# One program for Mamba and FFN: overlaid buffers, an early first group, another prologue and a stacked selection

**Trace summary.** One profiled execution on the slowest core, in us unless ns is written; L12 is line 12 of the kernel. 1 busy time (PEld: TensorE's weight loads), 2 busy tenths in 40 slices (PEclk: granted clock), 3 DMA queues, 4 the chain that ended last, 5 costly groups with the idle time before them and its releaser, 6 DMA issues. The chain is left out here.

```text
span 3188.6 us, 51709 instructions
## 1 busy us (share of the span) xinstructions
PE 2900.4 (91%) x17184; PEld 2302.7 (72%) x17184; DVE 2572.2 (81%) x3608; ACT 2033.6 (64%) x3312; POOL 2008.5 (63%) x2069
## 2 busy tenths in 40 slices
PE   5799998999999999989998639999999999999998
PEld 2677777777777777777777528888888888888886
DVE  0899999999999999999999747777777777777765
ACT  4788887888888788878886434444444444444443
POOL 3787888788878887887886414444444444444444
PEclk8999999999999999999999969999999999999999
DMA  1134233433333233334323510000000000000000
GB/s 38 36 75 85 59 74 73 87 67 70 77 78 70 65 87 67 72 75 87 64 57 80 138 33 14 20 19 18 18 19 18 19 20 20 20 21 21 27 14 20
DMA packets 67298, 161.38 MB, mean 51 GB/s; under 512 B 4128, under 2 KB 53536, under 8 KB 54240
## 3 DMA queue, kind: packets, MB, share of 16 engines
q0 software_dynamic: 13824, 100.67, 16.0%
q1 hardware_dynamic: 53216, 57.41, 5.4%
HBM read 40.62 MB, written 16.78 MB: 18 GB/s over the span
## 5 line engine op out<-in xcount | busy, mean ns | idle before, releaser
L648 DVE TENSOR_TENSOR_SCAN stage<-stage,bx_ps 128x512 f32<-128x512 f32 x1024 | 1219.6, 1209 | 151.9 <-PE bx_ps L682 104.6
L1128 POOL TENSOR_TENSOR stage<-stage 128x512 f32<-128x512 f32 x256 | 336.4, 1314 | 730.7 <-DVE stage L1402 440.8
L374 POOL TENSOR_SCALAR stage<-u_t,bc 128x512 f32<-128x512 f32 x1024 | 715.2, 794 | 103.0 <-PE bx_ps L682 101.5
L682 PE MATMUL ht_ps<-ident,stage 128*128 128x128 f32 x4096 | 625.2, 275 | 93.0 <-DVE y_acc L634 66.0
L520 ACT ACTIVATE stage<-delta,a_neg 128x512 f32<-128x512 f32 x1024 | 699.1, 718 | 13.9 <-DVE stage L648 13.7
L682 PEld LDWEIGHTS bx_ps<-ident,stage 128*128 128x128 f32 x4096 | 487.9, 142 | 259.0 <-issue 153.5
L682 PE MATMUL bx_ps<-ident,stage 128*128 128x128 f32 x4096 | 624.3, 275 | 31.9 <-POOL stage L374 31.9
L682 PEld LDWEIGHTS ht_ps<-ident,stage 128*128 128x128 f32 x4096 | 461.7, 141 | 145.2 <-DVE stage L648 92.8
L1408 DVE TENSOR_TENSOR f_a_parts<-stage,f_a_parts 128x512 fp32r<-128x512 f32 x256 | 245.9, 961 | 222.5 <-ACT f_a_parts L1209 222.4
L634 DVE SCALAR_TENSOR_TENSOR y_acc<-ht_ps,bc,y_acc 128x512 f32<-128x512 f32 x512 | 372.0, 727 | 0.9 <-PE ht_ps L682 0.9
L538 ACT ACTIVATE part<-ht_ps,bc 128x512 f32<-128x512 f32 x384 | 262.4, 683 | 124.1 <-PE ht_ps L682 124.0
(11 more groups left out here) (160 smaller groups left out, 4562.5 us busy)
## 6 DMA issues: line engine op xcount, KB each, us to landing
part_sum<-part POOLq DMA_DIRECT2D x96, 1024.0 KB, 7.0
stage<-x_between SPq DMA_DIRECT2D x32, 512.0 KB, 4.3
xs<-in_x SPq DMA_DIRECT2D x16, 512.0 KB, 8.2
xr<-in_x SPq DMA_DIRECT2D x16, 512.0 KB, 3.8
x_between<-xr SPq DMA_DIRECT2D x16, 512.0 KB, 2.9
out<-stage SPq DMA_DIRECT2D x16, 512.0 KB, 2.9
w_in<-in_w_in SPq DMA_DIRECT2D x1, 1024.0 KB, 5.8
stage<-in_w_gate SPq DMA_DIRECT2D x1, 1024.0 KB, 8.2
```

Of the source, the lines that this page charges most:

```text
L374: nc.gpsimd.tensor_scalar(v[:, n % 2, j], u_t[:, par, j], bc[:, par, j, n:n + 1], 1.0, ALU.mult, ALU.mult).then_inc(v_ready, 1)
L648: nc.vector.tensor_tensor_scan(h[:, n % 2, i], da[:, n % 2, i], bx_ps[i][:, :], 0.0, ALU.mult, ALU.add).then_inc(scan_done, 1)
L682: last = nc.tensor.transpose(out[:, i * P:(i + 1) * P], b, ident[:, :])
L1128: nc.gpsimd.tensor_tensor(aw[:, k], a[:, k], rw_all[:, par, k], ALU.mult).then_inc(aw_step, 1)
```

**Timings so far.**

| what | before |
|---|---|
| time, median of 3 | 3194.44 us |
| profiled execution, its own time / span | 3190.37 us / 3188.6 us |
| busy TensorE, VectorE, ScalarE, GpSimd | 91%, 81%, 64%, 63% of the span |
| VectorE in 200 to 1900 us | 1556.98 of 1700 us |
| TensorE in 2200 to 3100 us | 897.77 of 900 us |
| granted clock there | 0.98 and 1.00 |

**Reference program.**

```python
# Mamba: d_inner 512, 16 states, dt_rank 64, 4 taps
xc, z = jnp.split(x @ W_in.T, 2, axis=-1)
xc = silu(depthwise_causal_conv(xc, conv_w) + conv_b)
dBC = xc @ W_x.T
delta = softplus(dBC[..., :64] @ W_dt.T + b_dt)
Bm, Cm = dBC[..., 64:80], dBC[..., 80:]
deltaA = jnp.exp(delta[..., None] * -jnp.exp(A_log))
BX = delta[..., None] * Bm[:, :, None, :] * xc[..., None]
hs = scan(deltaA, BX)              # h[t] = deltaA[t] * h[t-1] + BX[t]
y = jnp.einsum('bldn,bln->bld', hs, Cm) + Dp * xc
out = y * silu(z) @ W_out.T

# FFN: 8 experts, top 2, 1024 hidden, LoRA rank 16, SCALE 2
probs = softmax(x @ gate_w.T)
vals, idx = top_k(probs, 2);  rw = vals / vals.sum(-1, keepdims=True)
weight = zeros((N, E)).at[arange(N)[:, None], idx].add(rw)
d1 = einsum('enr,efr->enf', einsum('nd,erd->enr', x, A1), B1) * SCALE    # d3 alike
act = silu((x @ w_gate.T)[None] + d1) * ((x @ w_up.T)[None] + d3)
out = einsum('ne,enf->nf', weight, act) @ w_down.T
out = out + einsum('ne,enr,edr->nd', weight, einsum('enf,erf->enr', act, A2), B2) * SCALE
# the block as a whole
x = x + layernorm(mamba(layernorm(x)));  x = x + layernorm(ffn(layernorm(x)))
```

**Modification.**

- The two phases become one block: each engine runs the Mamba program and then the FFN program without a barrier between. FFN buffers lie at the addresses of Mamba buffers; waits on Mamba's semaphores guard each first use.
- In the last sequence, where no next one is prepared, each engine runs pieces of the FFN's `prep(0)` at the positions of `PREP_EARLY`; the FFN weights are loaded when the buffer under them is free, and split there or right behind the last unit.
- Prologue: VectorE normalises sequences 0 and 1, convolves sequence 0 straight from PSUM, and computes its `delta` and `u`; the gate projection of sequence 0 follows the convolution.
- Selection: the high and low parts of `select_t` are stacked in the partitions (64 rows in place of two tiles of 32), so that the products with `half` and `expand[2:4]` take one matmul instead of two.
- Some positions in the Mamba loop are moved.

The core of the diff (indentation left out where a block moved):

```diff
-    XN_COPY, IN_COPY = ((4, 5), 1)
+    XN_COPY, IN_COPY = ((2, 3), 1)
-    X_IN, Z_IN = ((10, 13, 16, 20), (49, 52, 56, 58))
-    OUT = (18, 19, 22, 23, 25, 26, 27, 28)
+    X_IN, Z_IN = ((10, 13, 16, 20), (49, 52, 56, 59))
+    OUT = (18, 19, 22, 24, 26, 27, 28, 29)
-    BC_IN = (37, 39, 40, 42)
-    U_FLIP = (45, 48, 51, 54)
+    BC_IN = (38, 40, 41, 43)
+    U_FLIP = (45, 47, 51, 54)
-    RSTD, RSTD2 = (46, 39)
+    RSTD, RSTD2 = (48, 40)
-    DELTA = (43, 46, 49, 52)
-    STATS, NORM = ((30, 33, 35, 37), (53, 55, 57, 62))
-    STATS2 = (27, 28, 31, 35)
+    DELTA = (45, 48, 51, 57)
+    STATS, NORM = ((28, 31, 33, 35), (53, 55, 57, 62))
+    STATS2 = (27, 28, 31, 36)
...
 # VectorE, prologue
+    def normalise(s):
+        dve.wait_ge(rstd_done, s + 1)
+        for j in range(TT):
+            nc.vector.tensor_scalar(xs[:, j], xs[:, j], mv[:, j, 0:1], rstd[:, j:j + 1],
+                                    ALU.subtract, ALU.mult).then_inc(xn_done, 1)
+    def first_conv(c):
+        dve.wait_ge(tap_ready, c + 1)
+        for back in range(1, TAPS):
+            if back > 1:
+                dve.wait_ge(conv_step, (TAPS - 1) * c + back - 1)
+            nc.vector.scalar_tensor_tensor(xc[:, 0, c, back:T], side[:, x_bank(0, c), 0:T - back],
+                                           conv_w[:, c, TAPS - 1 - back:TAPS - back], xc[:, 0, c, back:T],
+                                           ALU.mult, ALU.add).then_inc(conv_step, 1)
...
+    for q in range(PIECES):
+        norm(0, q)
+    normalise(0)
...
+    for c in range(DC):
+        first_conv(c)
     for q in range(PIECES):
         norm(1, q)
+    normalise(1)
+    for c in range(DC):
+        first_delta(c)
...
 # VectorE, behind the last unit
-    for q in range(PIECES):
+    for q in range(Y1[-1] + 1):
         tail(SEQS - 1, 1, q)
+    early(101)
+    for name in FIRST_SPLIT:
+        split(name)
+    early(103)
+    for q in range(Y1[-1] + 1, PIECES):
+        tail(SEQS - 1, 1, q)
+        if q == STATS2[1] + 1:
+            for name in LAST_SPLIT:
+                split(name)
+    run()
...
 # TensorE
+                    else:
+                        early(DC * n + i)
...
+    side_free()
     for q in range(PIECES):
         tail(SEQS - 1, 1, q)
+    run()
...
 # FFN
+    PREP_EARLY = (28, 30, 32, 34, 36, 38, 43, 45, 49, 51, 53, 55, 57, 59, 61, 63)
+    NORM_EARLY = ((18, 21, 99), (101, 102, 103))
...
+    def early(q):
+        for s in range(2):
+            if q in NORM_EARLY[s]:
+                norm(s, (4, 5, NORM)[NORM_EARLY[s].index(q)])
+        if q in PREP_EARLY:
+            prep(0, 0, PREP_EARLY.index(q))
...
-                    for part in range(2):
-                        last = mm(side[:, :], half[:, k], select_t[:, part], part == 0, part == 1)
-                    last.then_inc(rw_done, 1)
+                mm(side_of(s)[:, :], half[:, k], select_t[:, :], True, True).then_inc(rw_done, 1)
...
-                        for part in range(2):
-                            last = mm(side[:, :], expand[:, 2 + k], select_t[:, part], part == 0, part == 1)
-                        last.then_inc(mask_done, 1)
+                    mm(side_of(m + 1)[:, :], expand[:, 2 + k], select_t[:, :], True, True).then_inc(mask_done, 1)
```

More of the change, by code:

```diff
@@ new lines, in mamba_phase @@
+    d_skip = sb("d_skip", [P, DC])
+    w_out = sb("w_out", [P, DC, DM])
+    xs = sb("xs", [P, TT, DM])
+    stats = sb("stats", [P, TT, 6])
+    mv = sb("mv", [P, TT, 2])
+    lnv = sb("lnv", [P, TT])
+    rstd = sb("rstd", [P, TT])
+    xn_t = sb("xn_t", [P, MC, T])
+    tap = sb("tap", [P, 2, TAPS - 1, T])
+    xc_zs = sb("xc_zs", [P, 2, 2, DC, T])
+    xc, zs = xc_zs[:, :, 0], xc_zs[:, :, 1]
+    dt_raw = sb("dt_raw", [DTR, T])
+    bc = sb("bc", [P, 2, TT, 2 * NS])
+    delta = sb("delta", [P, 2, DC, T])
@@ new lines, in mamba_phase @@
+    u_t = sb("u_t", [P, 2, TT, DI])
+    v = sb("v", [P, 2, TT, DI])
+    da = sb("da", [P, 2, DC, T])
+    h = sb("h", [P, 2, DC, T])
+    y_acc = sb("y_acc", [P, TT, DI])
+    part = sb("part", [P, 2, TT, DI])
+    part_sum = sb("part_sum", [P, TT, DI])
+    o = sb("o", [P, TT, DM])
+    stats2 = sb("stats2", [P, TT, 6])
+    mv2 = sb("mv2", [P, TT, 2])
+    lnv2 = sb("lnv2", [P, TT])
+    rstd2 = sb("rstd2", [P, TT])
+    xr = sb("xr", [P, TT, DM])
+    work_a = sb("work_a", [P, DC, T])
+    work_b = sb("work_b", [P, DC, T])
@@ new lines, in mamba_phase @@
+    y1, sp_abs = work_a, work_a
+    g, sp_relu, u = work_b, work_b, work_b
+    bx_ps = [ctx.enter_context(nc.psum_tensor(f"bx_ps{i}", [P, 512], F32)) for i in range(DC)]
+    ht_both = ctx.enter_context(nc.psum_tensor("ht_ps", [P, 2, 512], F32))
+    ht_ps = [ht_both[:, i] for i in range(2)]
+    side = ctx.enter_context(nc.psum_tensor("side", [P, 2, 512], F32))
+    loaded = sem("loaded")
+    a_exp = sem("a_exp")
+    setup = sem("setup")
+    ident_ready = sem("ident_ready")
+    xs_loaded = sem("xs_loaded")
@@ new lines, in mamba_phase @@
+    dve_passed = sem("dve_passed")
+    pool_passed = sem("pool_passed")
+    st_done = sem("st_done")
+    mv_done = sem("mv_done")
+    rstd_done = sem("rstd_done")
+    xn_done = sem("xn_done")
+    xn_tp = sem("xn_tp")
+    xn_t_ready = sem("xn_t_ready")
+    xin_done = sem("xin_done")
+    zin_done = sem("zin_done")
+    tap_step = sem("tap_step")
+    tap_ready = sem("tap_ready")
+    conv_step = sem("conv_step")
+    z_raw_ready = sem("z_raw_ready")
+    xc_ready = sem("xc_ready")
+    zs_ready = sem("zs_ready")
@@ new lines, in mamba_phase @@
+    dtr_done = sem("dtr_done")
+    bc_done = sem("bc_done")
+    dt_raw_ready = sem("dt_raw_ready")
+    bc_ready = sem("bc_ready")
+    dt_done = sem("dt_done")
+    abs_ready = sem("abs_ready")
+    relu_ready = sem("relu_ready")
+    exp_ready = sem("exp_ready")
+    ln_ready = sem("ln_ready")
+    delta_ready = sem("delta_ready")
+    u_ready = sem("u_ready")
+    u_tp = sem("u_tp")
+    u_t_ready = sem("u_t_ready")
+    v_ready = sem("v_ready")
+    bx_done = sem("bx_done")
+    da_ready = sem("da_ready")
@@ new lines, in mamba_phase @@
+    scan_done = sem("scan_done")
+    ht_done = sem("ht_done")
+    y_done = sem("y_done")
+    part_ready = sem("part_ready")
+    part_added = sem("part_added")
+    acc_tp = sem("acc_tp")
+    y1_done = sem("y1_done")
+    g_done = sem("g_done")
+    oproj_done = sem("oproj_done")
+    o_ready = sem("o_ready")
+    st2_done = sem("st2_done")
+    mv2_done = sem("mv2_done")
+    lnv2_done = sem("lnv2_done")
+    lnv_done = sem("lnv_done")
+    rstd2_done = sem("rstd2_done")
+    yn_done = sem("yn_done")
@@ new lines, in x_bank, with z_at, x_taken, sync @@
+    def x_bank(s, c):
+        return c % 2 if s == 0 else 0
+    def z_at(s, c):
+        return Z_IN[c] if s > 0 else X_IN[-1] + MC * (c + 1)
+    def x_taken(s, c):
+        return DC * s + max(0, c - 1 if s == 0 else c)
+    def sync(sp, ffn):
+        sp.dma_start(xs[:, :, :], x_v[0]).then_inc(xs_loaded, 16)
+        for dst, src in LOADS:
+            sp.dma_start(dst, src).then_inc(loaded, 16)
+        sp.wait_ge(xn_tp, MC)
+        sp.dma_start(xs[:, :, :], x_v[1]).then_inc(xs_loaded, 16)
+        def main(m, par, edge):
+            first, last = edge == 0, edge == SEQS - 1
+            ahead = edge in (None, 0, 1)
+            if ahead:
+                sp.wait_ge(xn_tp, MC * (m + 2))
+                sp.dma_start(xs[:, :, :], row(x_v, m + 2)).then_inc(xs_loaded, 16)
+            if edge not in (0, 1):
+                sp.wait_ge(x2_ready, m - 1)
+                sp.dma_start(row(x2_v, m - 2), xr[:, :, :]).then_inc(x2_stored, 16)
+                sp.wait_ge(x2_stored, 16 * (m - 1))
+            if not first:
+                sp.dma_start(xr[:, :, :], row(x_v, m - 1)).then_inc(xr_loaded, 16)
+        over_tiles(SEQS, main)
+        begin, run = ffn(sp)
+        begin()
+        sp.wait_ge(x2_ready, SEQS - 1)
+        sp.dma_start(x2_v[SEQS - 2], xr[:, :, :]).then_inc(x2_stored, 16)
+        sp.wait_ge(x2_stored, 16 * (SEQS - 1))
+        sp.dma_start(xr[:, :, :], x_v[SEQS - 1]).then_inc(xr_loaded, 16)
+        sp.wait_ge(x2_ready, SEQS)
+        sp.dma_start(x2_v[SEQS - 1], xr[:, :, :]).then_inc(x2_stored, 16)
+        sp.wait_ge(x2_stored, 16 * SEQS)
+        run()
@@ new lines, in tensor, with mm, onto, flip @@
+    def tensor(pe):
+        def mm(out_, lhs, rhs, start, stop):
+            return nc.tensor.matmul(out_, lhs, rhs, start=start, stop=stop)
+        def onto(out_, lhs, rhs, start=False):
+            return nc.tensor.matmul(out_, lhs, rhs, start=start, stop=True, skip_group_check=True)
+        def flip(out_, blocks):
+            for i, b in enumerate(blocks):
+                last = nc.tensor.transpose(out_[:, i * P:(i + 1) * P], b, ident[:, :])
+            return last
+        def prep(s, par, q):
+            if q in FLIP:
+                k = FLIP.index(q)
+                pe.wait_ge(xn_done, TT * (s + 1))
+                if s == 0:
+                    pe.wait_ge(mamba["y1_done"], DC * (SEQS - 1))
```

(156 more changed lines are left out.)

2466 lines of the change are left out of this document (1167 added, 1299 removed).

**Effect.** Faster: a run takes 1.7% less time than it did.

The kernel takes 3140.20 us (median of 4 runs, 3138.79 to 3143.50) against 3194.51 us before (4 runs): the ratio is 0.983, 95% interval 0.981 to 0.984. The profiled execution took 3139.97 us, its span is 3137.8 us, 50.9 us less than the span before.

The account below looks back on a forecast made before the run. Stretches bound differently: GpSimd's work at the start, serial work at the handover, TensorE in the FFN; VectorE nearly full in the loop. Terms of -24, -50, -15 and -7 sum to -96 us, giving 3098 us, range 3055 to 3140.

Parts of the forecast that it names:

- Start: Before the Mamba loop: VectorE takes over GpSimd's convolution and other work, so the loop starts near 60 us; minus 24 us.
- Handover: Between Mamba's last output projection and first FFN matmul: 62 us go, 12 us return in the last sequence; minus 50 us.
- FFN: In the FFN on TensorE: each of 16 groups drops four matmuls of about 0.23 us; minus 15 us.
- Mamba loop: In the Mamba loop: moved positions of some pieces remove waits on VectorE; minus 7 us, the least certain term.
- strongest rival: In the Mamba loop: new positions delay the scan's input 7 us per sequence, 112 in all; about 3205 us; slower 0.04.

**Why the prediction was right in direction and too large.**

**The main cause of the measured 54 us: two phases that no longer wait for each other, and a shorter prologue; 20 of what these gave went to moved positions in the Mamba loop.** By stages, the first scan comes 19.4 us earlier; the last sequence and the stretch from its last scan to the first FFN matmul, together, are 35.8 us shorter; the FFN is 14.0 us shorter; and the 15 sequences ahead of the last one are 18.4 us longer. With the old positions put back, and all else of the change kept, the kernel took 3120.0 us instead of 3140.2; with only the new positions, the kernel before took 3216.0 us instead of 3196.4. So the rest of the change is worth about 75 us. Of the 45 us that lie between the forecast of 96 and the 50.9 us of the two profiles, 25 are the loop, 14 the handover, 5 the start and 1 the FFN; no two errors cancelled.

**Start, forecast -24, measured -19.4: right in kind.** The convolution and the normalisations moved to VectorE, and the convolution ended 17.1 us earlier. The step that was mis-sized is the start of the loop "near 60 us"; it began at 65.3. The prediction named the move of the gate projection to directly behind the convolution, but put no price on it. By the trace it held up, together with a piece for the normalisation of sequence 1, the product that makes the raw step sizes: from the end of the convolution to these took 15.4 us, and 7.4 before, so 8 of the 17 us were lost there (no run put the projection back). The chain from there to the last input of the products, through ScalarE and TensorE, took 22.4 us against 22.7: making `delta` and `u` on a faster engine gave almost nothing. The rest, 10 us, came from the normalisation and the gate projection that no longer stand in front of the first product.

**Handover, forecast -50, measured -35.8.** The prediction took 62 us out of the stretch between the last output projection and the FFN, and put 12 us of preparation into the last sequence. That this stretch vanishes was right: all 66 us of it went. Two sizes were off. The price in the last sequence was put at 12 us and was 21.6: VectorE got 18.1 us more work in a sequence in which it was busy 98 of 100 us, so none of it found room. And the stretch from the last scan to the end of the projection grew by 8.8 us: the weight loads now run beside the last accumulating DMA, which adds up the partial sums of `y` and took 14.5 us to land (8.0 before); with three loads held back it took 9.1 us and the kernel 3136.1 us (median; the single runs of the two kernels overlap). The prediction looked for this price on VectorE alone and did not think of the DMA engines.

The early preparation carried little of the handover. With the single program but group 0 prepared behind the last unit, the kernel took 3146.3 us, only 6 us more: the early preparation moved 26 us out of the stretch between the phases and put 20 us into the last sequence. The larger part, 31 us, came with the single program itself; what of it is due to the dropped barriers, to the loading and splitting of the weights beside the end of Mamba, or to the preparation that fills the wait for the last sum was not taken apart.

**FFN, forecast -15, measured -14.0: right.** The prediction let each of 16 groups drop four matmuls at 0.23 us each. A group takes 79.14 instead of 80.13 us, and TensorE's busy time in it fell by about as much, from 80.0 to 78.8 us: TensorE had next to no gaps, so matmuls saved were time saved. No run put the split products back alone, and buffers of the FFN moved too, so this is read from the traces.

**Mamba loop, forecast -7, measured +18.4: this step failed.** The prediction gave the new order a gain because waits were left on VectorE, without following any moved piece to the one that waits for it. It named the opposite as its strongest rival, at 7 us per sequence; it came, at 1.2. (By the prediction's own other terms that rival would have given 3217 us, not 3205.) The main cause is one tuple of positions: on GpSimd the fourth chunk of the next sequence's `u`, the product of step size and input, was moved from position 52 to 57, and TensorE flips it at 54. TensorE stood there 11.1 us in 13 sequences, up to 0.9 us in each, and the scan behind it up to 1.0. With that tuple alone put back the kernel took 3125.3 us, 15 us less, and in its profile the sequences 1 to 14 took 107.8 to 108.9 us, about as before. With the earlier copy of the normalised input alone put back it took 3142.8 us, no gain.

The new positions also brought falls of TensorE's clock at the start of most sequences, behind a pause of 1.7 us. These look like the cause and were not: with the tuple of `u` put back such falls still came, and sequences with one took only 0.2 us longer than those without (means 108.5 and 108.3 us). Two later falls are another matter: these two sequences took 111.4 and 111.3 us where most took 109.3 to 110.1, so about 3 of the 18.4 us stand there. The 5 us between that run (3125.3) and the one with all old positions back (3120.0) stay open; such later falls are a candidate that no profile shows.

The measured time lies on the upper edge of the range (3140.2 us against 3055 to 3140); the sum had been built with a gain in the loop that had no row behind it.

**What to carry to other kernels.**

When a piece moves to another position in one engine's program, look up who waits for it and at which position: an engine that takes its work in order stops all of its other work too, and up to 0.9 us at one point of each sequence was worth 15 us over the loop. The same holds for work that is moved forward: the gate projection, set in front of the chain that the loop's start hangs on, cost 8 of the 17 us that the faster convolution had won. Filling a stage with work of the next one pays only on engines that have room there; VectorE had 2 us of 100, so 18 us of preparation cost 20. Loads that are brought forward run beside the DMA that ends the stage; holding back those that were not needed yet took its landing from 14.5 to 9.1 us.

**What the runs showed of the hardware.**

TensorE's granted clock fell to its lower level of 1.2 GHz behind waits of 1.63 to 1.70 us in 9 of 14 sequences of a loop in which TensorE is else busy some 92% of the time; four 128x128 flips then took 1.06 instead of 0.60 us for about 3 us. At waits of 1.23 to 1.25 us in the same place, in the profile of the kernel before, it did not fall. But in a kernel with the same positions, in which only the FFN's first group was prepared later, waits of 1.66 to 1.72 us stood in all 14 sequences, and the clock fell behind none of them: the length of the wait alone does not tell, and what else decides was not found.

Whether the fall costs anything depends on where it comes. About 6 us into a sequence it cost next to nothing: sequences 1 to 7 took 109.3 to 109.5 us in the changed kernel with a fall in each, and as long in that other kernel without one. Some 10 to 12 us into a sequence, one with a fall behind a wait of 1.01 us took 111.3 us, and one without, behind a wait of 1.58 us, took 110.2.

One accumulating DMA of 1 MB at the end of Mamba took 8.0 us to land in the kernel before, where the first load of weights was issued 2.6 us behind it; 14.5 us in the changed kernel, where three loads were issued ahead of it; and 9.1 us there with three loads held back.
